# Two PSUM banks for the attention scores, one for the transposes, and sums of squares on GpSimd alone

**Profiler page.** The page is one execution under the profiler, slowest core; times in us unless marked ns, Lnnn a source line. Parts: engine busy times, 40 slices in busy tenths (PEclk is TensorE's granted clock), DMA queues, the critical chain, the costliest instruction groups (busy, mean ns, idle before and its releaser), DMA issues.

```text
span 1805.4 us, 32770 instructions
## 1 busy us (share of the span) xinstructions
PE 1654.1 (92%) x11328; PEld 863.1 (48%) x11328; DVE 1408.6 (78%) x2018; ACT 1083.4 (60%) x1520; POOL 995.0 (55%) x870
## 2 busy tenths in 40 slices
PE   1999999899998999999899898999999999898998
PEld 0644454444444445454444444444444444444444
DVE  6787796878878687796878868677796878868686
ACT  4764755647566574655746566574656746566473
POOL 2156473655737456473654737456473654737455
PEclk9999999999999999999999999999999999999999
DMA  7031222203122131221213122031221312222022
GB/s 297 13 82 48 71 59 54 66 31 81 52 64 58 33 83 46 70 52 42 73 42 79 49 69 59 23 90 44 76 52 35 76 46 70 58 58 69 24 59 59
DMA packets 178942, 113.43 MB, mean 63 GB/s; under 512 B 142944, under 2 KB 142944, under 8 KB 178400
## 3 DMA queue, kind: packets, MB, share of 16 engines
q1 hardware_dynamic: 178912, 113.04, 22.9%
HBM read 29.10 MB, written 16.78 MB: 25 GB/s over the span
## 4 chain that ended last, share of the span: by engine, by line
issue 28%; POOL 27%; PE 19%; DVE 19%; ACT 7%; POOLq 0%; DMA 0%; DVEq 0%; ACTq 0%
POOL region L1100 10%; PE ud L400 8%; PE proj L329 5%; DVE region L673 4%; POOL region L1111 4%; PE ud L346 4%; DVE region L682 4%; POOL region L1095 4%; ACT region L885 3%; DVE region L620 3%; POOL region L1085 2%; POOL region L1089 2%; POOL region L1076 2%; POOL xs L1071 1%; DVE region L652 1%
## 5 line engine op out<-in xcount | busy, mean ns | idle before, releaser
L329 PE MATMUL proj<-wq,xT 128*128 128x512 f16 x2304 | 531.4, 380 | 20.5 <-issue 20.5
L400 PE MATMUL ud<-wdT,region 128*128 128x512 f16 x2048 | 499.1, 379 | 0.0
L346 PE MATMUL ud<-xT,wuT 128*128 128x512 f16 x2048 | 480.5, 380 | 2.0 <-ACT region L885 2.0
L1100 POOL TENSOR_TENSOR region<-region 128x512 f16<-128x512 f32 x256 | 327.7, 1285 | 85.4 <-ACT region L922 84.6
L329 PEld LDWEIGHTS proj<-wq,xT 128*128 128x128 f16 x2304 | 223.7, 98 | 283.0 <-issue 24.9
L346 PEld LDWEIGHTS ud<-xT,wuT 128*128 128x128 f16 x2048 | 194.1, 98 | 207.2 <-ACT region L885 3.8
L922 ACT CAST region<-region 128x512 f16<-128x512 f32 x256 | 159.0, 621 | 217.6 <-DVE region L662 217.6
L1111 POOL TENSOR_TENSOR region<-region 128x512 f32<-128x512 f32 x112 | 142.4, 1272 | 235.4 <-DVE region L682 235.4
L673 DVE TENSOR_SCALAR region<-region 128x1024 f16<-128x1024 f32 x128 | 134.6, 1052 | 168.2 <-ACT region L885 168.2
L400 PEld LDWEIGHTS ud<-wdT,region 128*128 128x128 f16 x2048 | 184.4, 98 | 163.3
L675 DVE SCALAR_TENSOR_TENSOR region<-region 128x1024 f16<-128x1024 f32 x128 | 209.7, 1638 | 4.4
(11 more groups left out here) (132 smaller groups left out, 2155.0 us busy)
## 6 DMA issues: line engine op xcount, KB each, us to landing
region<-region SPq DMA_DIRECT2D x384, 128.0 KB, 2.8
x_next<-in_L_attn_x_dram SPq DMA_DIRECT2D x16, 1024.0 KB, 5.3
region<-region SPq DMA_DIRECT2D x256, 64.0 KB, 2.0
out_dram<-region SPq DMA_DIRECT2D x64, 256.0 KB, 2.0
region<-in_L_ffn_w_up_dram SPq DMA_DIRECT2D x4, 1024.0 KB, 15.4
region<-in_L_ffn_w_down_dram SPq DMA_DIRECT2D x4, 1024.0 KB, 15.0
region<-in_L_attn_W_qkv_dram SPq DMA_DIRECT2D x4, 768.0 KB, 8.4
bias<-in_L_attn_b_qkv_dram SPq DMA_DIRECT2D x1, 768.0 KB, 11.7
```

The lines of the kernel that those rows point to most:

```text
L329: last = pe.matmul(proj[n % 2][:], xT[:, part, c, i * P:(i + 1) * P], wq16[:, wpart, c, col * C:(col + 1) * C], start=(k == 0), stop=(k == ...
L346: last = pe.matmul(ud[f % 2][:], wuT[:, c, f * P:(f + 1) * P], xT[:, part, c, :], start=(c == 0 and part == 0), stop=(c == CC - 1 and part ...
L400: last = pe.matmul(ud[i % 2][:], hT[:, part, f, i * P:(i + 1) * P], wdT[:, f, :], start=(f == 0 and part == 0), stop=(f == FC - 1 and part ...
L1100: pool.tensor_tensor(a_lo[:, 4 * j:4 * j + 4].rearrange("p a b -> p (a b)"), af[:, j % 2], a_hi[:, 4 * j:4 * j + 4].rearrange("p a b -> p ...
```

**Timings so far.**

| | before |
|---|---|
| median of 3 runs | 1806.48 us (1805.89 to 1806.66) |
| profiled execution, its time | 1807.13 us |
| its span in the trace | 1805.4 us |
| granted TensorE clock, mean | 0.998 |
| TensorE busy (matmuls) | 1654.1 us, 92% |
| VectorE busy | 1408.6 us, 78% |
| ScalarE busy | 1083.4 us, 60% |
| GpSimd busy | 995.0 us, 55% |

**Task.**

```python
def attn(x, W_qkv, b_qkv):
    qkv = (x @ W_qkv + b_qkv).reshape(B, N, 3, H, D)
    q, k, v = (qkv[:, :, 0], qkv[:, :, 1], qkv[:, :, 2])
    q = q * SCALE
    k = jax.nn.softmax(k, axis=-1)
    attn = jnp.einsum('bnhd,bngd->bnhg', q, k)
    out = jnp.einsum('bnhg,bngd->bnhd', attn, v)
    return out.reshape(B, N, C)

def _ternary_linear(x, w):
    alpha = jnp.mean(jnp.abs(w))
    w_t = jnp.sign(w) * (jnp.abs(w) > 0.5 * alpha).astype(w.dtype)
    rms = jnp.sqrt(jnp.sum(x * x, axis=-1, keepdims=True)) / jnp.sqrt(d)
    return jnp.einsum('bsd,fd->bsf', x / (rms + EPS), w_t)

def ffn(x, w_up, w_down):
    h = jax.nn.gelu(_ternary_linear(x, w_up), approximate=False)
    return _ternary_linear(h, w_down)

xn = _layernorm(x, axis=-1)
x = x + attn(xn, W_qkv, b_qkv) + ffn(xn, w_up, w_down)
```

**Change tried.** The scores get two PSUM banks (`sc0`, `sc1`), used by quarters in turn, and wait for the masking of the quarter two before. The transposes, of x and of k and q, get one bank (`tp`) where they had two, so each waits for the copy of the one before. `h_squares` on VectorE and its buffer `hpart` are gone. `square` of the first pair of chunks writes the accumulator `hacc`, now 1,024 wide, itself; GpSimd adds the other seven to it at that width, and then adds its two halves (`h_fold`), ahead of `turn_sums`.

```diff
-            "hpart": ((2, GT), F32), "hacc": ((GT,), F32), "xres": ((TILES, C), F32),
+            "hacc": ((2, GT), F32), "xres": ((TILES, C), F32),
...
-        tp = [psum(f"tp{n}", [P, 2 * GT], F16) for n in range(2)]
-        sc = psum("sc", [P, 4, P], F32)
+        tp = psum("tp", [P, 2 * GT], F16)
+        sc = [psum(f"sc{n}", [P, 4, P], F32) for n in range(2)]
...
             def turn_x(g, i, first=False):
                 pe.wait_ge(xlo_ready, 4 * g + i + 1)
-                if i >= 2:
-                    pe.wait_ge(xT_ready, 4 * g + i - 1)
+                if i >= 1:
+                    pe.wait_ge(xT_ready, 4 * g + i)
                 elif not first:
-                    pe.wait_ge(rows_out, 8 * g - 1 + i)
+                    pe.wait_ge(rows_out, 8 * g)
...
             def turn_qk(s, i, j):
                 n = 2 * i + j
                 pe.wait_ge((klo_ready, qlo_ready)[j], 4 * s + i + 1)
-                if n >= 2:
-                    pe.wait_ge(rows_out, 8 * s + n - 1)
+                if n >= 1:
+                    pe.wait_ge(rows_out, 8 * s + n)
...
             def scores(s, i, j):
-                wait_if_any(pe, af_ready, 16 * s + n)
+                wait_if_any(pe, af_ready, 16 * s + max(n - 1, 0))
...
                 for m in range(4):
-                    last = pe.matmul(sc[:, m], k_oct[:, 4 * (j % 2) + m], q_oct[:, 4 * j + m], start=True, stop=True)
+                    last = pe.matmul(sc[j % 2][:, m], k_oct[:, 4 * (j % 2) + m], q_oct[:, 4 * j + m], start=True, stop=True)
...
             def turn_sums(s):
                 pe.wait_ge(gelu_done, 16 * s + 16)
-                pe.wait_ge(hacc_ready, 7 * s + 7)
+                pe.wait_ge(hacc_ready, 8 * s + 8)
...
-            def h_squares(s, p):
-                dve.wait_ge(hsq_ready, 8 * s + p + 1)
-                wait_if_any(dve, hacc_ready, 7 * s + (0 if p < 2 else max(p - 2, 1)))
-                dve.tensor_tensor(hpart[:, p % 2], hsq[:, 0], hsq[:, 1], ALU.add).then_inc(hpart_ready, 1)
...
             def square(s, p):
                 act.wait_ge(gelu_done, 16 * s + 2 * p + 2)
-                wait_if_any(act, hpart_ready, 8 * s + p)
-                act.activation(hsq.rearrange("p a b -> p (a b)"), hf[:, p % 2], ACT.Square).then_inc(hsq_ready, 1)
+                if p == 0:
+                    wait_if_any(act, ss_turned, s)
+                else:
+                    wait_if_any(act, hacc_ready, 8 * s + p - 1)
+                act.activation((hsq if p else hacc).rearrange("p a b -> p (a b)"), hf[:, p % 2],
+                               ACT.Square).then_inc(hsq_ready, 1)
...
             def h_add(s, p):
-                if p == 1:
-                    wait_if_any(pool, ss_turned, s)
-                else:
-                    pool.wait_ge(hacc_ready, 7 * s + p - 1)
-                pool.wait_ge(hpart_ready, 8 * s + p + 1)
-                pool.tensor_tensor(hacc, hpart[:, 0] if p == 1 else hacc, hpart[:, p % 2],
-                                   ALU.add).then_inc(hacc_ready, 1)
+                pool.wait_ge(hsq_ready, 8 * s + p + 1)
+                wait_if_any(pool, hacc_ready, 8 * s + p - 1)
+                pool.tensor_tensor(hacc, hacc, hsq, ALU.add).then_inc(hacc_ready, 1)
+
+            def h_fold(s):
+                pool.wait_ge(hacc_ready, 8 * s + 7)
+                pool.tensor_tensor(hacc[:, 0], hacc[:, 0], hacc[:, 1], ALU.add).then_inc(hacc_ready, 1)
...
                 h_add(s, 7)
+                h_fold(s)
```

More of the change, by code:

```diff
@@ L139, in layer_kernel @@
             "K16": ((PAIRED, 2, 2 * D), F16), "Q16": ((PAIRED, 2, 2 * D), F16)})
-        hT, hf, hsq, hpart, hacc, xres = (work[n] for n in ("hT", "hf", "hsq", "hpart", "hacc", "xres"))
+        hT, hf, hsq, hacc, xres = (work[n] for n in ("hT", "hf", "hsq", "hacc", "xres"))
         KT, QT, V16, af, a_hi, a_lo = (work[n] for n in ("KT", "QT", "V16", "af", "a_hi", "a_lo"))
@@ L155, in layer_kernel @@
         ud = [psum(f"ud{n}", [P, GT], F32) for n in range(2)]
-        tp = [psum(f"tp{n}", [P, 2 * GT], F16) for n in range(2)]
-        sc = psum("sc", [P, 4, P], F32)
+        tp = psum("tp", [P, 2 * GT], F16)
+        sc = [psum(f"sc{n}", [P, 4, P], F32) for n in range(2)]
         ov = psum("ov", [P, OCT // 2, 2, D], F32)
-        w_banks = [tp[0][:].bitcast(F32), tp[1][:].bitcast(F32), sc[:].rearrange("p a b -> p (a b)"),
+        w_banks = [tp[:].bitcast(F32), sc[0][:].rearrange("p a b -> p (a b)"), sc[1][:].rearrange("p a b -> p (a b)"),
                    ov[:].rearrange("p n r d -> p (n r d)")]
@@ L214, in layer_kernel @@
         up_done, gelu_done = sem("up_done"), sem("gelu_done")
-        hsq_ready, hhi_ready, hlo_ready, hpart_ready = (
-            sem("hsq_ready"), sem("hhi_ready"), sem("hlo_ready"), sem("hpart_ready"))
+        hsq_ready, hhi_ready, hlo_ready = sem("hsq_ready"), sem("hhi_ready"), sem("hlo_ready")
         hacc_ready = sem("hacc_ready")
@@ L309, in turn_x @@
                 pe.wait_ge(xlo_ready, 4 * g + i + 1)
-                if i >= 2:
-                    pe.wait_ge(xT_ready, 4 * g + i - 1)
+                if i >= 1:
+                    pe.wait_ge(xT_ready, 4 * g + i)
                 elif not first:
-                    pe.wait_ge(rows_out, 8 * g - 1 + i)
+                    pe.wait_ge(rows_out, 8 * g)
                 for part in range(2):
                     for c in range(CC):
-                        last = pe.transpose(tp[i % 2][:, (part * CC + c) * P:(part * CC + c + 1) * P],
+                        last = pe.transpose(tp[:, (part * CC + c) * P:(part * CC + c + 1) * P],
                                             xs[:, i % 2, part, c * P:(c + 1) * P], ident[:])
@@ L353, in turn_qk @@
                 pe.wait_ge((klo_ready, qlo_ready)[j], 4 * s + i + 1)
-                if n >= 2:
-                    pe.wait_ge(rows_out, 8 * s + n - 1)
+                if n >= 1:
+                    pe.wait_ge(rows_out, 8 * s + n)
                 for m in range(PAIRED):
                     src = (K16, Q16)[j][:, m].rearrange("p a n -> p (a n)")
-                    last = pe.transpose(tp[j][:, m * P:(m + 1) * P], src, (order, q_order)[j][:])
+                    last = pe.transpose(tp[:, m * P:(m + 1) * P], src, (order, q_order)[j][:])
                 last.then_inc(qk_turned, 1)
@@ L407, in turn_sums @@
                 pe.wait_ge(gelu_done, 16 * s + 16)
-                pe.wait_ge(hacc_ready, 7 * s + 7)
+                pe.wait_ge(hacc_ready, 8 * s + 8)
                 for i in range(TILES):
-                    last = pe.transpose(ud[1][:, i * P:(i + 1) * P], hacc[:, i * P:(i + 1) * P], ident32[:])
+                    last = pe.transpose(ud[1][:, i * P:(i + 1) * P], hacc[:, 0, i * P:(i + 1) * P], ident32[:])
                 last.then_inc(ss_turned, 1)
@@ L661, in mask @@
                 wait_if_any(dve, alo_ready, 16 * s + max(n - 1, 0))
-                dve.tensor_tensor(af[:, j % 2].rearrange("p (m n) -> p m n", m=4), sc[:],
+                dve.tensor_tensor(af[:, j % 2].rearrange("p (m n) -> p m n", m=4), sc[j % 2][:],
                                   blocks[:].unsqueeze(1).broadcast_to([P, 4, P]),
@@ L730, in group @@
                     mask_quarter(2)
-                    h_squares(s, 2 * n)
                     v_first(s, n)
@@ L736, in group @@
                     h_parts(s, 2 * n + 1)
-                    h_squares(s, 2 * n + 1)
                 mask(s, 2, 0)
@@ L858, in x_out @@
                 act.copy(xT[:, :, :, i * P:(i + 1) * P],
-                         tp[i % 2][:].rearrange("p (a c t) -> p a c t", a=2, c=CC)).then_inc(xT_ready, 1)
+                         tp[:].rearrange("p (a c t) -> p a c t", a=2, c=CC)).then_inc(xT_ready, 1)
             def residual(s, i):
@@ L875, in qk_out @@
                     act.copy(rows[:, 0].rearrange("p (x m t) -> p x m t", x=8, m=PAIRED),
-                             tp[0][:].rearrange("p (m x t) -> p x m t", x=8, m=PAIRED)).then_inc(rows_out, 1)
+                             tp[:].rearrange("p (m x t) -> p x m t", x=8, m=PAIRED)).then_inc(rows_out, 1)
                 else:
                     act.copy(rows[:, 1].rearrange("p (z m u) -> p z m u", u=2, m=PAIRED),
-                             tp[1][:].rearrange("p (m z u) -> p z m u", u=2, m=PAIRED)).then_inc(rows_out, 1)
+                             tp[:].rearrange("p (m z u) -> p z m u", u=2, m=PAIRED)).then_inc(rows_out, 1)
             def gelu(s, f):
```

**After the run.** The kernel now needs 0.87% more time.

| | before | after |
|---|---|---|
| median | 1806.57 us (1805.89 to 1807.69, 4 runs) | 1822.53 us (1822.40 to 1823.23, 4 runs) |
| ratio | | 1.0087, 95% interval 1.0074 to 1.0099 |
| span of the profiled execution | 1805.4 us | 1820.4 us |
| granted TensorE clock, mean | 0.998 | 0.986 |
| GpSimd busy | 995.0 us, 55% | 1209.1 us, 66% |

What follows compares the result with a forecast made beforehand. TensorE, busy 92% of the span, was taken as the limit. Per group 6.2 us gained less 2.2 us given back, over 16 groups, made 64 us saved and 1,742 us; it said 1,745 us, range 1,712 to 1,790.

Steps and rivals of the forecast that it cites:

- The step that failed: Score matmuls: TensorE, busy 92%, is the limit; nearly all its 99.9 us wait for the only score bank goes, 6.2 us a group.
- The second step: GpSimd's sums of squares: seven double-width adds at most about 2.5 us each and a fold of about 1.3, 10 us more a group.
- its rival: VectorE and GpSimd slow each other where both run; every group about 1 us net later, about 1,822 us; chance of slower 0.12.
- The small terms: Start of the down projection: new TensorE waits of 0.7, 1 and 0.5 us, 2.2 us a group given back.
- The transposes of the sums: Start of the down projection: they wait for GpSimd's wider add and fold, whose end moves to about 905; 1 us a group.
- the prediction's own prices: GpSimd's sums: at most about 2.5 us for each double-width add, about 1.3 us for the fold.
- The single transpose bank: Start of the down projection: the q transpose must wait for the copy of k, 0.7 us a group.
- later attention weights: GpSimd, busy 17.15 of 19 us near the down projection: attention weights behind the fold come later, 0.5 us a group.
- almost all of TensorE's named idle time: TensorE's idle time behind a named releaser: almost all is the score matmuls' wait for VectorE, 99.9 us over 16 groups.
- the deletion on VectorE: Sums of squares: VectorE loses its add, 117.9 us in all; no separate saving in the forecast sum.
- its sign: Ahead of GpSimd's own add: 235.4 us of GpSimd's idle time spent waiting for VectorE's add, which would no longer occur.

**Why the prediction was wrong.**

- **The main cause.** The measured loss of 16 us is that of GpSimd's wide adds. With the sums alone changed and the banks as before the kernel took 1825.7 us; with the banks alone changed it took 1805.9 us, ratio 0.9996 (0.9986 to 1.0006); with both, 1822.5 us. The changed kernel with the seven adds of a group made 512 wide (the narrow adds, which leave half of seven squares out of the sums) took 1731.2 us, so their width costs 91.3 us.

- **The step that failed: that TensorE is the limit, and its score wait of 99.9 us therefore time to gain.** The wait went to 0.0 us and the time did not follow. With the banks alone changed, 95 us of it came back as waits of TensorE at five other places, 43.5 us of them for the Gelu ahead of the down projection. TensorE had arrived earlier and stood before the next result of the same slow chain. The page had said so: in the chain of waits of the kernel before TensorE holds 19%, GpSimd 27%, VectorE 19%, and 28% is issue; over 61 us of one group, where the score waits lie, it holds no piece of TensorE. About 98 us of the issue stand right ahead of GpSimd's adds, where the timeline shows GpSimd waiting for VectorE's add; with the banks alone changed they are still there. Busy time of 92% with one named wait looked like a limit. In the stretches where the wait lay, the chain ran from GpSimd to VectorE to ScalarE and back, and TensorE's matmuls filled the time beside it. A confirmation from the other side: with the narrow adds and the old single score bank the same score wait fell from 99.9 us to 31.9 us, and the time to 1734.3 us. The chain made the wait.

- **The second step: that GpSimd pays 10 us more a group out of time that it has to spare.** The size was too small and the place wrong. The add was put at 2.5 us at most, twice 1.27 us; it took 3.08 us. GpSimd's busy time rose by 1209.1 - 995.0 = 214 us, 13.4 us a group. It was not spare: GpSimd works off its instructions in the order of the program, and behind the adds stand the low halves of k, q, v and of the attention weights, which the chain needs. When the narrow adds were each followed by a small power that kept GpSimd occupied as long as a wide add does, the time rose from 1731.2 us to 1788.9 us: 57.7 of the 91.3 us, roughly, since VectorE's operation beside the adds (line 674, the low half of the Gelu outputs) also rose, from 1.67 to 1.78 us.

- **What the prediction left to its rival: that VectorE and GpSimd slow each other.** It gave 1,822 us for that, and 1822.5 us was measured. That the number agrees so closely is luck: the rival took a net delay of about 1 us a group, added up from no rows, and the runs show larger terms that nearly cancel, 91.3 us for the width of the adds against some 73 us for what VectorE no longer does. The mutual slowing itself is there. The timeline of the changed kernel shows it (start us, us, instruction), in two places of one group:

```profile
867.48 2.35 POOL L1103 TENSOR_TENSOR region<-region 128x1024 f32<-128x1024 f32 x1 [0.41 <-ACT region L885]
867.65 3.26 DVE L674 SCALAR_TENSOR_TENSOR region<-region 128x1024 f16<-128x1024 f32 x1
...
898.28 1.61 POOL L1080 TENSOR_TENSOR region<-region 128x512 f16<-128x512 f32 x1
898.91 2.06 DVE L674 SCALAR_TENSOR_TENSOR region<-region 128x1024 f16<-128x1024 f32 x1
899.85 3.34 POOL L1103 TENSOR_TENSOR region<-region 128x1024 f32<-128x1024 f32 x1
```

  In the first, GpSimd started first and took 2.35 us; VectorE's operation, 1.23 us where it runs undisturbed, took 3.26 us and ended 1.08 us after GpSimd's. In the second, VectorE's operation came behind a low half of GpSimd, which ended at 899.89; it ended at 900.97, again 1.08 us later, and GpSimd's wide add 2.22 us after that, which is about the whole of its undisturbed time (the shortest of the 112 took 2.35 us). So in these places the two do not share the time, one stands until the other is done. The Trainium skill states this in "SBUF — State Buffer", section "SBUF: two separate sides": where a VectorE operation with two inputs in SBUF meets a GpSimd operation that reads SBUF, whichever starts first holds the port pair that they share for its whole instruction, and the other waits. This case's trace agrees, with 3.26 = 2.18 + 1.08 us. VectorE's operation averaged 1.64 us in the kernel before and 1.93 us in the changed one. The part of the 91.3 us that the small powers did not bring back, 33.6 us, is what is left for this.

- **The small terms.** The transposes of the sums were expected to wait 1 us a group; they waited 33.2 / 16 = 2.1 us. By the prediction's own prices, 2.5 and 1.3 us, an add that began at 902.61 would have ended with its fold at about 906.4, and not at about 905. The single transpose bank was expected to cost 0.7 us a group; the wait of the k and q transposes for the copy was 4.2 us in all, 0.3 us a group, and that of the x transposes 3.6 us in all. The 0.5 us a group for later attention weights was not measured apart. Nor was the score wait almost all of TensorE's named idle time: it was 99.9 of 126.9 us, 15.1 us of the rest at the start of the kernel.

- **What removing VectorE's add is worth.** With the narrow adds and the banks as before the time was 1734.3 us, 73.1 us below the kernel before, measured beside it at 1807.4 us. So the deletion on VectorE, which the prediction credited with nothing on its own, was the gain; its sign was GpSimd's wait for VectorE's add, about 98 us of it on the chain. The width given to GpSimd for it cost more. The kernel of that run leaves out half of seven squares, so it is not shown that the sums can be had at that price.

- **The clock.** After TensorE's long wait for the Gelu its granted clock was 0.50, and its mean fell from 0.998 to 0.986, which makes about 51 us at the lower level. Hardly any of that is on the chain of waits of the changed kernel: after the first 50 us, in which the matmuls start, it holds TensorE at the lower level in the first group alone, for about 3.2 us (first fence, the pieces: start us, us, what; second, the window: us, PE busy, PEclk, DMA share, GB/s).

```profile
145.35 1.01 PE ud L409 x4
146.36 1.71 PE ud L399 x4
148.07 0.44 PE sc L371 x4
```

```profile
145.00:149.00 4.00, 3.65 (x14) 0.57 0.31 73
```

  At the upper level these would have taken about half, so the clock cost some 1.6 us on that chain, by this estimate. The runs agree. With the banks alone changed the mean was 0.991 at an unchanged time. With the gap ahead of the down projection filled by matmuls that nothing reads, the clock held there and, in the group read, fell later, and the kernel took 1824.5 us, 1.9 us more.

- **What stays open.** The split of the 91.3 us into 57.7 and 33.6 us is approximate, and what the second score bank is worth without the loss of a transpose bank was not run.

**What to carry to other kernels.**

Before a wait of the busiest engine is counted as time to gain, read the chain of waits: here the busiest engine held 19% of it, and taking its wait away moved the wait. Pieces of the chain called issue are to be looked up in the timeline; about 98 us of them were one engine waiting for another. The cheap test is to remove the wait alone and see whether the time follows. Work moved from VectorE to GpSimd is to be priced three times: at GpSimd's own rate with VectorE beside it (3.08 us here, where the double of the old add was 2.5 us), for all that stands behind it in GpSimd's order, and for the VectorE operations that then wait.

**What was not expected of the hardware.**

GpSimd's add of 128x512 took 1.27 us in the kernel before, where it started behind VectorE's add, and 2.17 us on average when it started beside VectorE's `scalar_tensor_tensor` of 1,024. The later start had spared it the contention: in the kernel before all 112 took 1.26 to 1.28 us. A power of four elements on GpSimd took 1.0 to 1.2 us, about as long as an add of 512.

An idle time of 2.71 us of TensorE was followed by about 3 us at a granted clock of 0.50; one of 2.72 us at the same place of a group, in the run with the banks alone changed, was followed by four matmuls in 1.04 us, at a granted clock of 1.00. The length of the gap alone did not decide it.
